# Rounding one step later, six slots, five key/value banks, and convolutions from the eighth unit on

### What does this kernel compute?

```python
xn = layernorm(x)
# attention block, input xn
a   = rmsnorm(xn, scale1)
q, k, v = split(a @ qkv_w.T)                    # 16 heads of 64
phi = lambda t: exp(-0.5 * t * t)
q, k = phi(q), phi(k)
kv  = einsum('bhnd,bhne->bhde', k, v)           # over all 8192 positions
z   = 1.0 / (einsum('bhnd,bhd->bhn', q, k.sum(2)) + 1e-06)
out = einsum('bhnd,bhde,bhn->bhne', q, kv, z)
x1  = xn + gamma * (out @ proj_w.T + proj_b)
mlp = gelu(rmsnorm(x1, scale2) @ conv1_w.T + conv1_b) @ conv2_w.T + conv2_b
attn = x1 + gamma * mlp
# feed-forward, input xn; fp4(.) quantizes and dequantizes blocks of 16:
# scale = max|block| / 6, round to the E2M1 grid, times scale
h   = silu(fp4(xn) @ fp4(w_gate).T) * (fp4(xn) @ fp4(w_up).T)
ffn = fp4(h) @ fp4(w_down).T
return x + attn + ffn
```

### What does the change do?

It touches several places of the same schedule.

- Items: `round_blocks`, `mag` and the GpSimd step of an item move from one beat after its `scale_blocks` to two beats after (`round_beat`) for the `kv` beats; later it stays at one. Up to near the end of the `kv` beats there are six slots instead of four, and a slot is chosen by least recent use.
- Statistics: from pair 6 on, `rstd` and `shift` come one beat after `stats`, and the norms one beat later too. In a `kv` beat ScalarE copies V ahead of the norms, with `rstd` last.
- `kv`: K and V of a tile take turns through five PSUM banks (0, 1, 2, 3, 7) instead of four; `kphi` and `vext` get three buffers; in the beat of tile t TensorE adds tile t-2, not t-1.
- Start: x tiles 4 to 9 and the first item loads wait until the V weights have landed.
- Units: convolutions are mixed in after 7 units, not 12. The folding of the conv weights (32 tiles) starts at the first unit, two to four tiles a beat, and no longer during the last `proj` beats.
- The account in `make_plan` charges other sums for units and convolutions and saves up 8.0 of VectorE's time at most, not 10.0.

```diff
@@ -55,10 +55,15 @@
     return p - 2 if p < 6 else 2 * p - 8
 
 
+def rstd_beat(p):
+
+    return stat_beat(p) + (0 if p < 6 else 1)
+
+
 def norm_beat(n):
 
     p = n // 2
-    return stat_beat(p) + 1 + (n % 2 if p >= 6 else 0)
+    return rstd_beat(p) + 1 + (n % 2 if p >= 6 else 0)
 
 
 def make_plan(T_all, T_own):
@@ -73,8 +78,8 @@
     for g in range(T_own // 4):
         convs += [('conv1', (g, q)) for q in range(4)]
         convs += [('conv2', 4 * g + i) for i in range(4)]
-    beats += units[:12]
-    rest, tail, done = units[12:], 8, 0
+    beats += units[:7]
+    rest, tail, done = units[7:], 8, 0
     for k, u in enumerate(rest):
         beats.append(u)
         upto = (k + 1) * (len(convs) - tail) // len(rest)
@@ -115,14 +120,14 @@
             cd += 3.8 if a < T_own // 2 else 0.5
             cp += 2.4 if a < T_own // 2 else 0.0
         elif kind == 'unit':
-            cd -= 0.4
+            cd -= 1.0
             cp += 4.2
             items.append(Item('h', a, b))
         elif kind == 'conv1':
-            cd += 6.9
+            cd += 6.0
             cp += 6.9
         elif kind == 'conv2':
-            cd += 5.4
+            cd += 4.6
             cp += 5.0
         room = 3
         while jobs and room and kind != 'unit':
@@ -134,7 +139,7 @@
             items.append(Item(k, jobs[0][1], b))
             jobs.pop(0)
             room -= 1
-        cd = min(cd, 10.0)
+        cd = min(cd, 8.0)
         cp = min(cp, 10.0)
     assert not jobs, jobs
     return beats, items
...
@@ -189,14 +194,25 @@
         first_beat.setdefault(kind, b)
 
 
-    by_beat = [[] for _ in range(NB + 1)]
+
+    last_kv = first_beat['fin'] - 1
+    by_beat = [[] for _ in range(NB + 2)]
+    by_round = [[] for _ in range(NB + 3)]
     n_quant = n_pool = n_fold = 0
-    uses = [0] * NSLOT
-    loads = [0] * NSLOT
+    uses = [0] * (NSLOT + 2)
+    loads = [0] * (NSLOT + 2)
+    user = [None] * (NSLOT + 2)
     for n, it in enumerate(items):
         it.n = n
-        it.slot = n % NSLOT
+        free = NSLOT + 2 if it.beat <= last_kv - 2 else NSLOT
+        it.slot = min(range(free), key=lambda k: (user[k].n if user[k] else -1, k))
+        it.prev, it.next = user[it.slot], None
+        if it.prev:
+            it.prev.next = it
+        user[it.slot] = it
         by_beat[it.beat].append(it)
+        it.round_beat = it.beat + (2 if it.beat < last_kv else 1)
+        by_round[it.round_beat].append(it)
         it.quant = it.kind in 'gudxh'
         it.load = 0
         if it.kind not in 'hx':
@@ -227,17 +243,23 @@
...
 
 
 
-    fold_st = [f % 2 if f < 8 else f % 6 for f in range(32)]
+    fold_st = [f % 6 if f < 18 else 4 + f % 2 for f in range(32)]
     fold_before = [max([e for e in range(f) if fold_st[e] == fold_st[f]], default=None)
                    for f in range(32)]
     fold_use = [sum(fold_st[e] == fold_st[f] for e in range(f + 1)) for f in range(32)]
+    fold_last = [max(f for f in range(32) if fold_st[f] == k) for k in range(6)]
     fold_loads, fold_ops = {}, {}
-    f = 0
-    for b, (kind, a) in enumerate(beats):
-        if f < 32 and (kind == 'unit' or kind == 'proj' and a >= T_own - 4):
-            fold_loads[b] = [f, f + 1]
-            fold_ops[b + 1] = [f, f + 1]
-            f += 2
+    f, b = 0, first_beat['unit']
+    for k in [2, 4] + [3] * 4 + [2] * 7:
+        if f == 0:
+            fold_loads[b - 3] = [0, 1]
+            fold_ops[b] = [0, 1]
+        else:
+            fold_loads[b] = list(range(f, f + k))
+            fold_ops[b + 1] = list(range(f, f + k))
+            b += 1
+        f += k
+    assert f == 32, f
 
     es = ExitStack()
 
...
     A0 = SLOT0 + NSLOT * SLOTB
     KB = 1024
 
-    val = [at(f'val{i}', [128, C], F32, SLOT0 + i * SLOTB) for i in range(NSLOT)]
-    mag = [at(f'mag{i}', [128, C], F32, SLOT0 + i * SLOTB + 4096) for i in range(NSLOT)]
-    out = [at(f'out{i}', [128, C], BF16, SLOT0 + i * SLOTB + 4096) for i in range(NSLOT)]
-    scl = [at(f'scl{i}', [128, 64], F32, SLOT0 + i * SLOTB + 8192) for i in range(NSLOT)]
-    inv = [at(f'inv{i}', [128, 64], F32, SLOT0 + i * SLOTB + 8448) for i in range(NSLOT)]
...
     xb = [at(f'xb{i}', [128, C], F32, A0 + (112 + 4 * i) * KB) for i in range(6)]
     xn1 = [at(f'xn1_{i}', [128, C], BF16, A0 + (136 + 2 * i) * KB) for i in range(4)]
     ksq = [at(f'ksq{i}', [128, C], F32, A0 + (144 + 4 * i) * KB) for i in range(2)]
-    kphi = [at(f'kphi{i}', [128, C], BF16, A0 + (152 + 2 * i) * KB) for i in range(2)]
-    vext = [at(f'vext{i}', [128, NH * 65], BF16, A0 + 156 * KB + 2080 * i) for i in range(2)]
+    kphi = [at(f'kphi{i}', [128, C], BF16, A0 + (152 + 2 * i if i < 2 else 18) * KB)
+            for i in range(3)]
+    vext = [at(f'vext{i}', [128, NH * 65], BF16,
+               A0 + (156 * KB + 2080 * i if i < 2 else 20 * KB)) for i in range(3)]
     rowt = at('rowt', [1, C], F32, A0 + 40 * KB)
     ident = at('ident', [128, 128], BF16, A0 + 44 * KB)
 
...
     def width(occ):
         return 512 if occ < 5 else 256
 
+
+    def kv_bank(t, k):
+        return (0, 1, 2, 3, 7)[(4 * t + k) % 5]
+
     def q_bank(n):
-        return n % 4 if n < 8 else 6 + n % 2
+        return (2, 3, 1, 0)[n % 4] if n < 8 else 6 + n % 2
 
     P_own = OG0 * 2
     stats_of = {}
     for p in range(2, T_all // 2):
         stats_of.setdefault(stat_beat(p), []).append(p)
+    rstds_of = {}
+    for p in range(2, T_all // 2):
+        rstds_of.setdefault(rstd_beat(p), []).append(p)
     norms_of = {}
     for n in range(4, T_all):
         norms_of.setdefault(norm_beat(n), []).append(n)
...
         x_load(0)
         x_load(1)
         sp.wait_ge(L_k[3], 16)
-        for n in range(2, 6):
+        x_load(2)
+        x_load(3)
+        sp.wait_ge(L_v[5], 16)
+        for n in range(4, 10):
             x_load(n)
-        for n in range(4):
-            x_load(n + 6)
         for b, (kind, a) in enumerate(beats):
             if kind == 'kv':
                 for n in norms_of.get(b, []):
...
                         ).then_inc(A_tr, 1)
 
         def c1_fold(f):
-            if f < 2:
-                ac.wait_ge(P_pj, 2 * 8)
-            elif f == 4:
-                ac.wait_ge(P_pj, 2 * 12)
-            elif f == 8:
-                ac.wait_ge(P_pj, 2 * T_own)
-            elif f == 12:
-                ac.wait_ge(P_q, NQ)
+            ac.wait_ge(P_pj, 2 * T_own)
             ac.wait_ge(L_cw[fold_st[f]], 16 * fold_use[f])
             ac.wait_ge(L_const[1], 16)
             engine.activation(c1[f // 2][:, (f % 2) * C:(f % 2 + 1) * C],
...
             ac.wait_ge(P_k, 2 * t + hh + 1)
             if t >= 2:
                 ac.wait_ge(A_kphi, t - 1)
-            engine.activation(ksq[t % 2][:, hh * 512:(hh + 1) * 512], B[hh][:], AF.Square
+            engine.activation(ksq[t % 2][:, hh * 512:(hh + 1) * 512], B[kv_bank(t, hh)][:], AF.Square
                               ).then_inc(A_ksq, 1)
 
         def k_phi(t):
             ac.wait_ge(A_ksq, 2 * t + 2)
-            if t >= 2:
-                ac.wait_ge(P_kv, t - 1)
-            engine.activation(kphi[t % 2][:], ksq[t % 2][:], AF.Exp, scale=-0.5
+            if t >= 3:
+                ac.wait_ge(P_kv, t - 2)
+            engine.activation(kphi[t % 3][:], ksq[t % 2][:], AF.Exp, scale=-0.5
                               ).then_inc(A_kphi, 1)
 
         def v_copy(t, hh):
             ac.wait_ge(P_v, 2 * t + hh + 1)
-            ac.wait_ge(G_init, 6)
-            if t >= 2:
-                ac.wait_ge(P_kv, t - 1)
-            engine.copy(vext[t % 2][:].rearrange("p (h e) -> p h e", e=65)
+            ac.wait_ge(G_init, 6 if t < 2 else 7)
+            if t >= 3:
+                ac.wait_ge(P_kv, t - 2)
+            engine.copy(vext[t % 3][:].rearrange("p (h e) -> p h e", e=65)
                         [:, hh * 8:hh * 8 + 8, 0:64],
-                        B[2 + hh][:].rearrange("p (h e) -> p h e", e=64)).then_inc(A_v, 1)
+                        B[kv_bank(t, 2 + hh)][:].rearrange("p (h e) -> p h e", e=64)).then_inc(A_v, 1)
 
         def q_phi(g, j):
             n = g * 8 + j
...
                 k_square(t, 0)
                 k_square(t, 1)
                 k_phi(t)
-                for p in stats_of.get(b, []):
-                    rstd(p)
                 if t == 0:
                     turned(2)
                     turned(3)
                 ns = norms_of.get(b, [])
+                v_copy(t, 0)
                 for n in ns[:1]:
                     norm(n)
-                v_copy(t, 0)
                 v_copy(t, 1)
                 for n in ns[1:]:
                     norm(n)
+                for p in rstds_of.get(b, []):
+                    rstd(p)
                 for n in ns:
                     if n >= T_all - T_own:
                         own_norm(n - (T_all - T_own))
...
                 for k in range(C // w):
                     p = pair0[a] + k
                     ac.wait_ge(P_gate, p + 1)
-                    if k == 0 and it.n >= NSLOT:
```

(85 more changed lines are left out.)

### What does the profiler show before the change?

One profiled execution on the slowest core, in us unless ns is written; L12 is line 12 of the kernel. 1 busy time (PEld: TensorE's weight loads), 2 busy tenths in 40 slices (PEclk: granted clock), 3 DMA queues, 4 the chain that ended last, 5 costly groups with the idle time before them and its releaser, 6 DMA issues.

```text
span 1554.8 us, 20638 instructions; the slowest of 8 cores (1536.0 to 1554.8 us)
## 1 busy us (share of the span) xinstructions
PE 1364.4 (88%) x6496; PEld 617.4 (40%) x6496; DVE 1053.1 (68%) x1256; ACT 691.6 (44%) x1017; POOL 542.5 (35%) x473
## 2 busy tenths in 40 slices
PE   2798889778888899799859778999999999999999
PEld 1344334334344444233224323444444446444444
DVE  3677787788888889868628999998986566311111
ACT  3476666446577776767535114523531442300000
POOL 3223333454423234437642664443432322200000
PEclk9899999889999999999979889999999999999999
DMA  9687776667744334996896441545433128995982
GB/s 296 206 202 191 211 209 191 188 163 227 198 132 115 90 95 153 207 203 184 223 244 235 101 136 55 137 128 141 104 88 103 54 60 133 205 190 134 188 191 81
DMA packets 273866, 248.38 MB, mean 160 GB/s; under 512 B 224848, under 2 KB 224864, under 8 KB 273760
## 3 DMA queue, kind: packets, MB, share of 16 engines
q1 hardware_dynamic: 234768, 113.85, 34.4%
q0 software_dynamic: 30928, 108.05, 21.5%
q10 hardware_dynamic: 8064, 25.17, 5.4%
HBM read 129.56 MB, written 64.49 MB: 125 GB/s over the span
## 4 chain that ended last, share of the span: by engine, by line
PE 54%; DVE 13%; DMA 11%; issue 10%; ACT 6%; POOL 4%; ACTq 0%; DVEq 0%; SPq 0%; POOLq 0%
PE ps L1406 13%; PE ps L1261 11%; PE ps L1453 10%; PE ps L1435 6%; PE ps L1424 6%; DMA val<-w_gate 5%; PE ps L1294 3%; DVE val L982 3%; PE ps L1336 2%; DVE scl L967 2%; POOL out L1135 2%; DVE bnb L933 2%; DMA stB<-qkv_wT 1%; ACT vext L742 1%; DVE val L985 1%
## 5 line engine op out<-in xcount | busy, mean ns | idle before, releaser
L1261 PE MATMUL ps<-w,xT 128*128 128x512 bf16 x2048 | 475.8, 392 | 20.0 <-DVE w L1033 15.0
L1135 POOL TENSOR_TENSOR out<-val,scl 128x1024 bf16<-128x1024 f32 x126 | 248.4, 1971 | 605.8 <-DVE val L985 605.6
L1406 PE MATMUL ps<-rg,xqT 128*128 128x512 bf16 (+1 forms) x1536 | 322.2, 371 | 42.7 <-DVE val L1079 42.6
L1261 PEld LDWEIGHTS ps<-w,xT 128*128 128x128 bf16 x2048 | 203.8, 101 | 264.3 <-issue 51.3
L1406 PEld LDWEIGHTS ps<-rg,xqT 128*128 128x128 bf16 x1536 | 151.5, 100 | 208.9 <-issue 66.9
L982 DVE SCALAR_TENSOR_TENSOR val<-mag,val 128x1024 f32<-128x1024 f32 x126 | 156.0, 1238 | 73.0 <-ACT mag L766 73.0
L975 DVE TENSOR_TENSOR val<-val,inv 128x1024 f32<-128x1024 f32 x126 | 191.4, 1519 | 13.5 <-DVE inv L973 0.5
L766 ACT ACTIVATE mag<-val 128x1024 f32<-128x1024 f32 x126 | 132.4, 1055 | 120.5 <-DVE val L975 118.8
L967 DVE TENSOR_REDUCE scl<-val 128x64 f32<-128x1024 f32 x126 | 152.5, 1210 | 36.4 <-DMA val<-w_gate 28.1
L985 DVE SCALAR_TENSOR_TENSOR val<-mag,val 128x1024 f32<-128x1024 f32 x126 | 165.3, 1312 | 13.5 <-DVE val L982 0.5
L1453 PE MATMUL ps<-wd,hqT 128*128 128x512 bf16 x704 | 152.4, 379 | 0.1
(11 more groups left out here) (90 smaller groups left out, 1248.6 us busy)
## 6 DMA issues: line engine op xcount, KB each, us to landing
xb<-x_all SPq DMA_DIRECT2D x64, 512.0 KB, 5.9
cst<-conv_wT SPq DMA_DIRECT2D x32, 512.0 KB, 6.5
val<-w_gate POOLq DMA_DIRECT2D x22, 512.0 KB, 6.6
val<-w_up POOLq DMA_DIRECT2D x22, 512.0 KB, 5.5
val<-w_down POOLq DMA_DIRECT2D x22, 512.0 KB, 5.1
hqd<-out POOLq DMA_DIRECT2D x44, 256.0 KB, 2.6
xo<-x_all SPq DMA_DIRECT2D x16, 512.0 KB, 4.7
oad<-xo POOLq DMA_DIRECT2D x16, 512.0 KB, 5.3
```

What stands on the lines that cost most here:

```text
L1135: engine.tensor_tensor(blk(out[sl][:]), blk(val[sl][:]), scl[sl][:].unsqueeze(2).broadcast_to([128, 64, QB]), ALU.mult).then_inc(G_out, 1)
L1261: mm = engine.matmul(bank[:], xt[:, kc, i * 128:(i + 1) * 128], wq_[part, kc][:, hh * 512:(hh + 1) * 512], start=kc == 0, stop=kc == 7)
L1406: mm = engine.matmul(bank[:, 0:w], xqT[kc][:, t * 128:(t + 1) * 128], ring[occ % 2][m][kc][:, 0:w], start=kc == 0, stop=kc == 7)
```

### How long did it take before?

| what | us |
|---|---|
| median of 3 runs (lowest, highest) | 1559.52 (1554.78, 1560.02) |
| the profiled execution, its own time | 1556.38 |
| its span on the slowest core (core 2) | 1554.8 |
| spans of the other cores | 1536.0 to 1547.3 |
| TensorE matmul busy | 1364.4 (88%) |
| VectorE busy | 1053.1 (68%) |
| ScalarE busy | 691.6 (44%) |
| GpSimd busy | 542.5 (35%) |
| first and last start of the key/value sums (L1304) | 57.0, 618.6 |
| first start of the gate/up matmuls (L1406) | 790.3 |
| first start of the down matmuls (L1453) | 1398.5 |
| TensorE waits for VectorE's V weights at the start (L1261 <- L1033) | 15.0 |

### What happened to the run time?

Faster: a run takes 4.0% less time than it did.

The changed kernel takes 1506.16 us, median of 4 runs (1489.61 to 1514.39), against 1557.15 us before (1554.17 to 1560.02, 4 runs); the ratio to before is 0.9595, 95% interval 0.9533 to 0.9657. (In two of the four runs the cores of one die ran at a lower clock, and the ratio leaves them out; the other two took 1489.61 and 1498.37 us.) The profiled execution took 1489.61 us, and its slowest core spans 1488.0 us.

A forecast was written before the change was run, and what follows sets the result against it. TensorE was held up by ScalarE in the first stage, with VectorE the next limit; 57 (sums) + 4 (start) + 15 (units) - 5 (folds) = 71 us off 1559.5 gave 1488 us, range 1460 to 1528.

The forecast's parts named there:

- 57 us saved at 8.0 us a tile: First stage, sums of 64 tiles: from 8.91 to 8.0 us a tile, 63 x 0.9 = 57 us saved.
- 7.7 and 8.0: First stage, us a tile after the change: 7.7 from VectorE's 7.0 plus small gaps, 8.0 with some waits returning.
- TensorE is held up by ScalarE's late V copy; the change takes each link apart: First stage: TensorE stood 65.9 us before L1304 for the V copy, ScalarE 47.9 for `nall`; these round trips leave the path.
- Rounding comes two beats later: First stage: one of the links taken apart so that round trips leave the path; no size of its own.
- VectorE becomes the next limit: First stage: VectorE, busy 79 us of 100 or 7.0 us a tile, is the limit that TensorE meets next.
- 4 us from the order of the first loads: Start: loading V weights ahead of x tiles returns about 4 of the 15.0 us.
- 15 us from five units beside convolutions, 5 us lost to denser folds: Units: five now beside convolutions return about 3 us each, 15 us; denser conv weight folding may cost 5 at the first.
- VectorE is already 92% busy at 560 to 620 us: Rival, first stage: VectorE holds the tile at 8.9 us, crowded folds stall ScalarE 15 us; near 1570 us; slower 0.05.
- the piece of 5.44 us: Units ahead of the convolutions, where TensorE waits for VectorE: a 5.44 us piece on the chain with nothing waited for.

### Why was the prediction right?

The forecast was 1488 us in a range of 1460 to 1528, 71 us off; measured were 1506.16 us median, 51.0 less than before, and a ratio of 0.9595, which is about 63 us off. The main cause of the outcome is the first stage: the 64 key/value sums start within 494.5 us instead of 551.5, and these 57.0 us compare with 60.4 that the mean core gained in all. Before, ScalarE and VectorE handed work to each other several times within one tile (statistics to `rstd` to `nall` to the norm; quantized values to `mag` to rounding), each in a fixed order, so that each stood idle for the other: VectorE was busy only 79 us of 100, TensorE 85. With these handovers a tile apart VectorE is busy 92 us of 100 and TensorE 93. From 100 to 540 us (means of the 8 cores) VectorE waited 34.9 us for `mag` before and has no such wait now, and TensorE's wait for the V copy fell from 59.3 to 14.6 us.

The runs took the first stage apart in two groups: the items (six slots, rounding two beats later) and the chain (V copied earlier, statistics later, the sum of tile t-2). What was forecast, point by point:

- "57 us saved at 8.0 us a tile." Right in size: 57.0 measured, 7.85 us a tile (494.5 / 63) against 8.75 (551.5 / 63). That it is so exact is luck. The forecast took 8.91 us for the old tile from the slowest core alone, and its 7.7 and 8.0 for the new one are worked out from no row; the two errors cancelled.
- "TensorE is held up by ScalarE's late V copy; the change takes each link apart." Right as to the symptom and incomplete as to the cure: it credits all links together. The runs show that one group is enough. With the items alone, everything else of the first stage but the order of the first loads put back, the sums took 496.9 us; with the chain, five banks and third buffers alone they took 514.3; with items and chain both put back, and the banks and third buffers kept, they took 553.8, the old time. Five banks and third buffers thus bring nothing by themselves. The separate gains of 54.6 and 37.2 us do not add up, since both groups open the same loop between two engines: VectorE's wait for `mag` is 35.3 us with neither group and at most 1.6 us on any core with either.
- "Rounding comes two beats later." With the chain in place this is not what helps: of the 19.8 us that the items add there, the two slots give 17.5 (rounding one beat later, 496.8 us with six slots against 514.3 with four), and they do it by ending VectorE's wait for loads (25.4 us with four, none listed with six); the later rounding gives 2.3. How the 54.6 us of the items alone divide was not run.
- "VectorE becomes the next limit." Borne out in part: the chain of waits from 200 to 300 us, led by TensorE's projections before (27.7%), now runs through VectorE's steps, and no projection is in it. But TensorE is near full too (93.2 us of 100, and the matmuls of a tile alone take 7.39 of its 7.85 us). With both near full the group that comes second adds little: 2.4 us for the chain on top of the items, 19.8 the other way round. Which of the two engines stops it no run shows.
- "4 us from the order of the first loads." TensorE's wait for V weights fell from 15.0 to 5.2 us, but the first sum came only 2.1 us earlier. Three effects meet there. The order of the loads alone gave 2.4 us (items and chain put back), the later statistics and ScalarE's new order about 7 (61.6 us without them, 54.6 with), and summing tile t-2 costs 6.3, a beat.
- "15 us from five units beside convolutions, 5 us lost to denser folds." The stage gained 16.4 us, not 10. With the convolutions moved back to the thirteenth unit 10.1 us were lost, so 15 was too much; 6.3 come from the folds' new place or the plan's account, so a net cost of 5 us did not appear.
- "VectorE is already 92% busy at 560 to 620 us", the rival by which the kernel would end near 1570 us. The same row spoke against it: TensorE was busy all 60.00 us there, and the sums of eight tiles started from 566.5 to 618.6 us, about 7.4 us a tile, beside a VectorE at 92%.

The term that was left out is the end of the first stage. The prediction let the 57 us pass on whole; 14.0 were given back before the first projection matmul. An item that is rounded two beats later holds its slot a beat longer. A load of `w_down` therefore went out only at 540.98 us, VectorE stood 9.1 us for it and ScalarE 11.86 us behind VectorE, in front of the squares that TensorE's queries needed. With rounding one beat later and all else as changed, the sums took 496.8 us and this stretch 49.2 instead of 62.2, near the 48.2 of before, and no wait for a load of `w_down` is left there on any core. It is the delay that costs, not the step from six slots back to four: with four slots throughout the stretch took 64.1 us with the later rounding and 49.8 without it. So the later rounding costs 13.0 us at the end and gains 2.3 in the sums when the rest is there. That kernel's ratio to before was 0.9576 (0.9435 to 0.9716), which is not measurably better than 0.9595, so a gain in the whole time stays unproved. The total came close because this miss of 14.0 was partly offset by the units, which gave 6.4 more than forecast.

Counted from the start to the first projection matmul, the whole change gained 45.1 us (656.4 to 611.3). The items without anything of the chain, the banks or the buffers gained 47.8 (608.6), and chain and six slots with rounding one beat later gained 55.3 (601.1). So beside the items the chain brought nothing by the end of the stage, as far as the scatter of about 2 us lets one see: it gained 2.4 us in the sums and lost 4.3 in the stretch behind them.

Rounding later also leans on the two slots. With four slots and rounding two beats later the sums took 731.9 us, and VectorE stood 227.5 us from 100 to 560 us before loads. The delay needs the slots; the slots do not need the delay.

What stays open: why the sums took 513.5 us with only the sum's tile put back, and 499.4 with the statistics and ScalarE's order put back as well (a lower clock on two cores of the first explains 3 us); and which of folds and account gives the 6.3 us.

### What carries over to other kernels?

When two in-order engines each wait on the other within one iteration, with neither near full, put one handover an iteration apart first and measure: here either of two cuts gave most of the gain (54.6 or 37.2 of 57.0 us), and the second then met engines that were already near full. Count the buffers before delaying a stage by an iteration, since work that stays longer in its slot delays the load behind it. And look at the end of the pipelined stage, where the delayed work is drained: a saving measured to the last iteration is not yet a saving of the kernel.

### What did the runs show of the hardware?

Some of VectorE's steps stretch while GpSimd works. The changed kernel's timeline in the units (core 4; start us, us, engine, operation):

```profile
826.14 0.19 DVE L1003 TENSOR_SCALAR scl<-scl 128x64 f32<-128x64 f32 x1
...
826.93 4.67 POOL L1215 TENSOR_TENSOR c<-cst,gamsb 128x1024 bf16<-128x1024 f32 x2
827.10 5.58 DVE L1008 TENSOR_TENSOR val<-val,inv 128x1024 f32<-128x1024 f32 x1
...
835.29 2.78 POOL L1167 TENSOR_TENSOR out<-val,scl 128x1024 bf16<-128x1024 f32 x1 [3.70 <-DVE val L1018]
836.39 2.77 DVE L1018 SCALAR_TENSOR_TENSOR val<-mag,val 128x1024 f32<-128x1024 f32 x1
```

```profile
L1003 DVE TENSOR_SCALAR scl<-scl x126: 194/195/7103, 48.5 to 1260.3; 128x64 f32<-128x64 f32 x126
L1008 DVE TENSOR_TENSOR val<-val,inv x126: 1224/1226/5593, 49.4 to 1263.4; 128x1024 f32<-128x1024 f32 x126
```

The multiplication of L1008, 1.23 us in its median (the second fence: ns minimum, median, maximum, then first and last start), took 5.58 us while GpSimd folded two conv tiles for 4.67 us beside it; L1018 took 2.77 instead of 1.23 beside a GpSimd step of 2.78 us. This is no chance pairing. Of the 126 runs of L1008 on this core nine took 3.1 to 5.6 us, and all nine ran beside a GpSimd step; of the 117 short ones only four did, for less than 0.9 us. Not every step is stretched: the reduction of L1000 ran beside GpSimd 72 times of 126 and never took over 1.4 us. The small step of L1003, 0.19 us by its median, took 7.10 at 872.98 us beside three GpSimd steps in a row. The kernel before had the same, and its timeline (core 2) shows what the piece of 5.44 us at 904.95 us was, which the prediction could only call a piece with nothing waited for:

```profile
904.72 4.66 POOL L1183 TENSOR_TENSOR c<-cst,gamsb 128x1024 bf16<-128x1024 f32 x2
904.89 5.58 DVE L975 TENSOR_TENSOR val<-val,inv 128x1024 f32<-128x1024 f32 x1
```

Eight such multiplications of 5.6 to 6.2 us stand from 858 to 946 us, each beside folds. So folding tiles on GpSimd holds VectorE up in the units ahead of the convolutions. That this makes those units slow is argued and not shown: no run took the folds away from GpSimd.

The Trainium skill, GPSIMD Engine Reference, section 1 Specifications, says that GpSimd's SBUF interfaces are shared with VectorE, with contention for VectorE instructions that have two SBUF inputs or use a 2-port mode. This trace agrees for L1008 and L1018, which have two SBUF inputs, and for the reduction of L1000, which has one and is not stretched. L1003 has one input and is stretched; whether it ran in a 2-port mode no run here shows.

TensorE's granted clock in the first stage rose along with its work: 0.95 from 100 to 500 us before and 1.00 after, full speed being 2.4 GHz. Core 2, windows of the two kernels, before first (window and its length, then busy us and count of PE, PEld, DVE, ACT and POOL, the clock, the busy share of the DMA engines, GB/s):

```profile
100.00:500.00 400.00, 341.28 (x1734) 159.32 (x1732) 318.42 (x409) 248.80 (x372) 160.10 (x149) 0.95 0.65 182
```

```profile
100.00:500.00 400.00, 380.38 (x2039) 181.97 (x2037) 368.36 (x474) 293.97 (x441) 174.79 (x164) 1.00 0.72 197
```

On the other cores it was 0.95 to 0.97 before and 0.99 or 1.00 after. In the kernel before the clock fell for some microseconds at a time to its lower level, 1.2 GHz, for instance from about 149 to 152 us (0.50 in windows of 1 us), when TensorE had just waited 2.52 us for the V copy. A part of the 57.0 us may therefore be matmuls that no longer ran at the lower level; how much was not separated.
